# One of three q/k depthwise tiles in a single pass on four column tiles, with both ends of the kernel reordered

**Profiler page.** One profiled execution on the slowest core, in us unless ns is written; L12 is line 12 of the kernel. 1 busy time (PEld: TensorE's weight loads), 2 busy tenths in 40 slices (PEclk: granted clock), 3 DMA queues, 4 the chain that ended last, 5 costly groups with the idle time before them and its releaser, 6 DMA issues.

```text
span 800.5 us, 10995 instructions
## 1 busy us (share of the span) xinstructions
PE 699.7 (87%) x3994; PEld 373.2 (47%) x3994; DVE 493.6 (62%) x596; ACT 456.2 (57%) x1043; POOL 139.1 (17%) x122
## 2 busy tenths in 40 slices
PE   5747859999998989999999899999999899996781
PEld 4613235555554544645455346454545445554220
DVE  3263238576492388959593498695843787588254
ACT  1235418475766545768585835867676567555252
POOL 3000003020322110413131202122221110111131
PEclk9559869999999989999999989999999899999695
DMA  9213278547494466668677426282739234570336
GB/s 201 22 39 81 45 143 169 136 114 160 87 203 113 88 117 171 137 166 169 155 163 184 88 67 175 79 221 72 205 87 209 67 85 120 150 193 17 79 79 157
DMA packets 86300, 100.32 MB, mean 125 GB/s; under 512 B 13476, under 2 KB 63208, under 8 KB 86248
## 3 DMA queue, kind: packets, MB, share of 16 engines
q1 hardware_dynamic: 85552, 99.19, 53.8%
q10 hardware_dynamic: 696, 0.45, 0.3%
HBM read 35.11 MB, written 12.58 MB: 60 GB/s over the span
## 4 chain that ended last, share of the span: by engine, by line
PE 77%; ACT 7%; DVE 5%; issue 4%; POOL 4%; DMA 1%; ACTq 0%; POOLq 0%; DVEq 0%
PE slot L980 21%; PE slot L966 18%; PE stat L952 7%; PE gs L1005 6%; PE slot L962 6%; PE slot L993 5%; PE slot L1024 5%; PE slot L1020 5%; POOL gsum L403 2%; PE stat L946 2%; ACT z L471 1%; DMA qkT<-in_L_conv_wv_dram 1%; DVE xr L760 1%; ACT acc L561 1%; PE slot L913 1%
## 5 line engine op out<-in xcount | busy, mean ns | idle before, releaser
L980 PE MATMUL slot<-P,wdw 128*64 128x256 f32 x1536 | 181.9, 391 | 13.8 <-issue 13.8
L966 PE MATMUL slot<-z,wT 64*128 64x512 f32 x768 | 182.7, 616 | 6.3 <-DVE z L722 6.0
L748 DVE SCALAR_TENSOR_TENSOR vt<-Yv,dw_v,vt 128x1024 f32<-128x1024 f32 x128 | 171.5, 1340 | 0.0
L980 PEld LDWEIGHTS slot<-P,wdw 128*64 128x64 f32 x1536 | 109.3, 140 | 90.5 <-issue 43.6
L966 PEld LDWEIGHTS slot<-z,wT 64*128 64x128 f32 x768 | 72.3, 191 | 93.7 <-issue 85.5
L605 ACT ACTIVATE acc<-slot 128x1024 f32<-128x1024 f32 x48 | 49.2, 1026 | 113.9 <-PE slot L980 113.8
L748 DVE SCALAR_TENSOR_TENSOR vs<-Yv,dw_v,vs 128x512 f32<-128x512 f32 x128 | 110.3, 862 | 0.0
L403 POOL TENSOR_TENSOR gsum<-z 128x512 f32<-128x512 f32 x13 | 43.6, 3356 | 248.5 <-ACT z L471 248.5
L561 ACT ACTIVATE acc<-acc 128x256 f32<-128x256 f32 x192 | 77.4, 417 | 0.0
L525 ACT ACTIVATE Yq<-slot,bias 128x512 f32<-128x512 f32 x96 | 60.3, 685 | 0.0
L403 POOL TENSOR_TENSOR osq<-osq 128x512 f32<-128x512 f32 x14 | 23.9, 1704 | 206.1 <-ACT osq L577 206.1
(11 more groups left out here) (149 smaller groups left out, 747.9 us busy)
## 6 DMA issues: line engine op xcount, KB each, us to landing
P<-Yq SPq DMA_DIRECT2D x384, 132.0 KB, 3.2
xr<-in_x_dram SPq DMA_DIRECT2D x36, 384.0 KB, 6.7
out_dram<-xr SPq DMA_DIRECT2D x32, 384.0 KB, 6.8
z<-in_x_dram SPq DMA_DIRECT2D x28, 384.0 KB, 5.3
xs<-in_x_dram SPq DMA_DIRECT2D x24, 384.0 KB, 5.6
taps<-in_L_conv_dwq_dram SPq DMA_DIRECT2D x12, 2.2 KB, 2.2
taps<-in_L_conv_dwk_dram SPq DMA_DIRECT2D x12, 2.2 KB, 2.2
qkT<-in_L_conv_wq_dram ACTq DMA_DIRECT2D x1, 96.0 KB, 2.0
```

The lines of the kernel that those rows point to most:

```text
L748: nc.vector.scalar_tensor_tensor(out=o, in0=src, scalar=wcol, in1=o, op0=ALU.mult, op1=ALU.add).then_inc(tap_done if n == ROUNDS else tap_ ...
L966: last = nc.tensor.matmul(dst[:, HN * j:HN * j + HN], wT[half(j), g, 128 * t:128 * t + 128], zb[half(j), g, :], start=(g == 0), stop=(g == ...
L980: last = nc.tensor.matmul(dst[64 * i:64 * i + 64, PX * p:PX * p + PX], wdw[:, NG * t + g, dd, :], P3[t][:, g, :].rearrange("p (a e) -> p a ...
```

**Starting point.**

| | before |
|---|---|
| time, median of 3 runs | 800.69 us (798.46 to 801.4) |
| profiled execution | 802.24 us, span 800.5 us |
| mean granted TensorE clock | 0.924 of full |
| TensorE busy | 699.7 us (87%) |
| VectorE busy | 493.6 us (62%) |
| ScalarE busy | 456.2 us (57%) |
| GpSimd busy | 139.1 us (17%) |
| DMA moved | 100.32 MB, mean 125 GB/s |
| copies P3 <- Yq | 384 of 132.0 KB, 3.2 us from issue to landing (median) |

**Reference program.**

```
xn  = group_norm(x, 32 groups)            # over 6 channels x 64 x 64
xl  = layernorm over channels(xn) * ln1_w + ln1_b
q, k, v = dwconv3x3(conv1x1(xl, wq | wk | wv), dwq | dwk | dwv)   # zero padding
q, k = q, k / max(norm over the 4096 pixels, 1e-12)               # 8 heads of 24 channels
attn = softmax(q k^T * scale)             # 24 x 24 in each head
o   = attn v
out = x + layernorm over channels(o) * ln2_w + ln2_b
```

**Change tried.** Depthwise tile 0 (the first 128 channels of q and k) is laid out as 16 groups of 8 channels, each with sixteen shifted copies (four rows by four columns) on 128 rows. One matmul with 32 output columns then gives a group, and four groups stand side by side on four column tiles; the tile takes 16 copies instead of 8, and 60 small loads bring the depthwise weights instead of 24. Tiles 1 and 2 stay as they were. At the start the bias matmuls stand behind the first mean, VectorE's work is reordered, and the load of the next statistics stands behind the copies of a step. At the end the outputs of chunks 10 and 11 move into the last softmax; the outputs of chunks 12 to 15 each get buffers of their own, and a part of their evacuation moves from ScalarE to VectorE.

```diff
+ONE_PASS = (0,)
+CG1 = 8
+NG1 = 16
+COMBOS1 = [(s, e) for s in range(4) for e in range(4)]
+EARLY1 = [u for u in range(16) if COMBOS1[u][0] < 3]
+LATE1 = [u for u in range(16) if COMBOS1[u][0] == 3]
+REPS = [16 * len(COMBOS1) if t in ONE_PASS else REP for t in range(3)]
...
-PLAIN = ["o0", "o1", "d0", "gm", "var", "d1", "T0", "gv", "d2", "T1", "c0", "T2", "ovar", "c1", "c2", "mean", "gram", "c3", "c4"]
-SOFT = ["d0", "n", "var", "d1", "rk", "T0", "d2", "at", "T1", "c0", "T2", "o0", "c1", "o1", "c2", "ovar", "mean", "gram", "c3", "c4"]
...
+PLAIN = "o0 o1 d0 gm var d1 T0 gv d2 T1 c0 T2 ovar c1 c2 mean gram c3 c4"
+SOFT = "d0 n var d1 rk T0 d2 at T1 c0 T2 o0 c1 o1 c2 ovar mean gram c3 c4"
+ORDERS = {
+    -3: "mean",
+    -2: "var@0 mean@1 c0 c1 c2 var@1 c3 c4",
+    -1: "c0 mean c1 c2 var@2 c3 c4",
+    0: "d0 d1 T0 d2 T1 c0 T2 c1 c2 mean gram c3 c4",
+    CH - 2: "d0 d1 T0 d2 T1 T2 gram",
+    CH - 1: "d0 d1 T0 d2 T1 T2 gram",
+    CH: "n o0@10 rk o1@10 o0@11 at o1@11 ovar@10 ovar@11",
+    CH + 1: "o0@12 o1@12 o0@13 ovar@12 o1@13 o0@14 ovar@13 o1@14 o0@15 ovar@14 o1@15 ovar@15",
+}
...
-        P3 = [sb(f"P3_{t}", [128, NG, RUN]) for t in range(NQ)]
+        P3 = [sb(f"P3_{t}", [128, NG1 if t in ONE_PASS else NG, RUN]) for t in range(NQ)]
...
         def out_bufs(q):
 
-            if q in (CH - 3, CH - 1):
-                return z[:, 0], sq, rstd
-            return ow[:, :, :], osq, rstd2
+            return {11: (z[:, 0], sq[:, :, :], rstd[:, :]),
+                    12: (P3[0][:, 0:6].rearrange("p a b -> p (a b)")[:, 0:G3 * HN].rearrange("p (g n) -> p g n", g=G3),
+                         Yq[0][:, 0:2].rearrange("p a b -> p (a b)")[:, 0:G3 * HN].rearrange("p (g n) -> p g n", g=G3), gsum),
+                    13: (P3[1][:, 0:6].rearrange("p a b -> p (a b)")[:, 0:G3 * HN].rearrange("p (g n) -> p g n", g=G3),
+                         Yq[1][:, 0:2].rearrange("p a b -> p (a b)")[:, 0:G3 * HN].rearrange("p (g n) -> p g n", g=G3), rstd2[:, :]),
+                    14: (P3[2][:, 0:6].rearrange("p a b -> p (a b)")[:, 0:G3 * HN].rearrange("p (g n) -> p g n", g=G3),
+                         Yq[2][:, 0:2].rearrange("p a b -> p (a b)")[:, 0:G3 * HN].rearrange("p (g n) -> p g n", g=G3), rstd[:, :]),
+                    15: (ow[:, :, :], osq[:, :, :], gsum)}.get(q, (ow[:, :, :], osq[:, :, :], rstd2[:, :]))
+
+        def residual(q):
+            turned_flat = qkT[:, :, :, :].rearrange("p k q x -> p (k q x)")
+            return {12: wT[:, :, 0:HN],
+                    13: turned_flat[:, 0:G3 * HN].rearrange("p (g n) -> p g n", g=G3),
+                    14: turned_flat[:, G3 * HN:2 * G3 * HN].rearrange("p (g n) -> p g n", g=G3),
+                    15: xr[:, 0]}.get(q, xr[:, q % 2])
+
+        def v_sums(c):
+
+            whole = {14: xs[:, :, :], 15: z[:, 1]}.get(c)
+            if whole is not None:
+                return whole[:, 0:2].rearrange("p g n -> p (g n)"), whole[:, 2]
+            return vt[:, c % 4, :], vs[:, c % 4, :]
...
+        tap_loads = []
+        for t in range(NQ):
+            if t in ONE_PASS:
+                for a, z1, v in kernel_rows(CG1, NG1 * t, NG1):
+                    for u, (s, e) in enumerate(COMBOS1):
+                        for ro in range(2):
+                            if 0 <= s - ro <= 2:
+                                tap_loads.append((taps1[u:128:16, a:z1, ro, 3 - e:6 - e], v[:, :, s - ro, :]))
+            else:
+                for a, z1, v in kernel_rows(CG, NG * t, NG):
+                    for u, (s, cp) in enumerate(COMBOS):
+                        for ro in range(2):
+                            if 0 <= s - ro <= 2:
+                                tap_loads.append((taps[u:128:8, a:z1, ro, cp:cp + 3], v[:, :, s - ro, :]))
...
+                elif q == LATE_OUT:
+                    sp.wait_ge(conv_done, NT * CH)
+                elif q < CH - 1 and q > LATE_OUT:
+                    sp.wait_ge(gram_done, CH)
+                elif q == CH - 1:
+                    sp.wait_ge(stored[0], 32 * 6)
                 else:
                     sp.wait_ge(stored[q % 2], 32 * (q // 2))
-                load_x(xr[:, q % 2], q, xr_in[q % 2])
+                load_x(residual(q), q, residual_in(q)[0])
+
+            def store(q):
+                sp.wait_ge(fin_done, q + 1)
+                for j in range(2):
+                    sp.dma_start(pixels(out_v, q, j), residual(q)[half(j)]).then_inc(stored[q % 2], 16)
 
             def replicate(e, t, which):
 
-                for u in which:
+                if t in ONE_PASS:
+                    for u in ((EARLY1, LATE1, EARLY1 + LATE1)[which]):
+                        s, col = COMBOS1[u]
+                        at = (2 * (1 - s % 2) + 1 - col % 2) * PLANE + (s // 2) * QP + col // 2
+                        sp.dma_start(P3[t][u:128:16, :, 0:RUN - 1], Yq[t][:, e % 2, at:at + RUN - 1]).then_inc(rep_in[t], 16)
+                    return
+                for u in (EARLY, LATE, EARLY + LATE)[which]:
                     s, cp = COMBOS[u]
                     rp = 1 - s % 2
                     at = (2 * rp + cp) * PLANE + (s // 2) * QP
...
             for dst, src in tap_loads:
                 sp.dma_start(dst, src).then_inc(taps_in, 16)
 
-            for d in STEPS:
+            for d in range(FIRST_STEP, CH):
                 e = d + 1
                 for t in range(NQ):
-                    if rep_at(d):
+                    if in_range(e):
                         if e > 0:
                             sp.wait_ge(dw_done, NQ * (e - 1) + t + 1)
                         sp.wait_ge(evac_done, NT * e + t + 1)
-                        replicate(e, t, EARLY if e % 4 < 3 else EARLY + LATE)
-                    if t == 0 and stats_of(d + 1):
+                        replicate(e, t, 0 if e % 4 < 3 else 2)
+                    if t == 0 and d >= 0 and stats_of(d + 1):
                         load_stats(stats_of(d + 1))
-                if rep_at(d) and e % 4 < 3:
+                if in_range(e) and e % 4 < 3:
                     for t in range(NQ):
                         sp.wait_ge(evac_done, NT * (e + 1) + t + 1)
-                        replicate(e, t, LATE)
+                        replicate(e, t, 1)
+                if d < 0:
+                    load_stats(stats_of(d + 1))
                 if 4 <= d + 4 < CH:
                     load_z(d + 4)
-                if 0 <= d - 3 < CH:
+                if 0 <= d - 3 <= LATE_OUT:
                     load_residual(d - 3)
-                if out_at(d):
-                    q = d - 4
-                    sp.wait_ge(fin_done, q + 1)
-                    for j in range(2):
-                        sp.dma_start(pixels(out_v, q, j), xr[half(j), q % 2]).then_inc(stored[q % 2], 16)
+                if 0 <= d - 4 < LATE_OUT - 2:
+                    store(d - 4)
+            load_residual(CH - 3)
+            load_residual(CH - 2)
+            store(CH - 6)
+            load_residual(CH - 1)
+            for q in range(CH - 5, CH):
+                store(q)
...
-            def out_evacuate(d, h):
-                q = d - 4
-                ps = slot_of(d, f"o{h}")
+            def out_evacuate(tok):
+
+                _, h, q = tok
+                ps = slot_of(tok)
+                ob, squares, _ = out_bufs(q)
                 act.wait_ge(o_mm, 2 * q + h + 1)
-                late = q > CH - 4
-                ob, squares, _ = out_bufs(q)
-                if q > 0:
-                    act.wait_ge(fin_done, q - late)
+                if 0 < q < 11:
+                    act.wait_ge(fin_done, q)
+                elif q == 11:
+                    act.wait_ge(norm_done, NQ * CH)
+                elif q == CH - 1:
+                    act.wait_ge(fin_done, 11)
+                lead = int(q >= LATE_OUT and h == 0)
                 for i, g in enumerate(((0, 1), (2,))[h]):
-                    nc.scalar.activation(ob[:, g], ps[:, HN * i:HN * i + HN], ACT.Copy, scale=vec[:, g, 2:3])
-                if q > 0:
-                    act.wait_ge(ovar_done, q - late)
+                    if i >= lead:
+                        nc.scalar.activation(ob[:, g], ps[:, HN * i:HN * i + HN], ACT.Copy,
+                                             scale=1.0 if q >= LATE_OUT else vec[:, g, 2:3])
+                if 0 < q < 11:
+                    act.wait_ge(ovar_done, q)
                 n = HN * (2 - h)
-                nc.scalar.activation(squares[:, 2 * h:3 if h else 2].rearrange("p a n -> p (a n)"), ps[:, 0:n],
+                nc.scalar.activation(squares[:, 2 * h + lead:3 if h else 2],
+                                     ps[:, HN * lead:n].rearrange("p (a n) -> p a n", n=HN),
                                      ACT.Square).then_inc(o_done, 1)
...
             setup()
+            affine(0)
+            affine(1)
+            square(0)
+            biases()
             for d in STEPS:
...
             def finish(q):
+                ob, _, factor = out_bufs(q)
```

(239 more changed lines are left out.)

325 lines of the change are left out of this document (143 added, 182 removed).

**Effect.** New time over old: 1.147, so slower.

The changed kernel takes 918.36 us (median of 4 runs, 913.29 to 921.35) against 800.02 us before: a ratio of 1.147 (95% interval 1.141 to 1.154). It is 15% slower, where 758 us was forecast.

A forecast was written before the change was run, and what follows sets the result against it. The prediction took TensorE to set the pace in the middle, so a shorter depthwise stage would count nearly in full. Its terms 16 + 4 + 9 + 6 + 8 = 43 us gave 758 us, range 742 to 781.

The forecast's parts named there:

- the term for the extra copies: Middle: 32 copies a chunk instead of 24, on DMA engines at 0.67, lower the gain from 23 to 16 us.
- the gain of the single pass: Middle: a shorter depthwise tile 0 saves 1.4 us a chunk, 23 us over 16 chunks, of which 16 us are left.
- strongest objection: Middle: extra copies late in every chunk, 2.5 us more wait than matmuls save, 40 us in all, 814 us; chance slower 0.04.
- The single pass itself: Depthwise tile 0: one pass on four column tiles takes 2.1 us instead of 3.53, between 1.77 and 2.89 us.
- the biases off the chain: Start: bias matmuls (6.65 us) leave the chain but return partly ahead of the first variance, saving 4 us.
- copies no longer held behind a statistics load: Start: the 13.79 us gap before the first depthwise tile shrinks as the statistics load now follows the copies, saving 9 us.
- two outputs moved out of the last steps into the softmax: End: two outputs of 5.84 us go into the idle softmax; VectorE becomes the limit, so 6 of 12 us count.
- the outputs behind it: End, 52 us behind the attention: private buffers let four outputs overlap, but VectorE takes on more; 8 us saved.
- Both ends together: Start and end: the terms outside the middle save 27 us.

The follow-up runs named there:

- the ends alone: The changed kernel with no tile in one pass (all three tiles as before, 24 copies a chunk), both ends reworked: 766.43 us, ratio 0.958 to before.

**Why the forecast was wrong: the new copies were counted but taken to run at the pace of the old ones, and they had about half as many packets under way.**

**The outcome and its cause.** The kernel went from 800.0 to 918.4 us because the sixteen copies a chunk that fill the one-pass tile each write 8 destination rows instead of 16, and such copies have only about half as many packets under way (8.7 against 15.6) and moved 105 GB/s instead of 198. TensorE waited 121.6 us for copies, and 14.6 us more before the first tile. With the same copies, bytes and matmuls, but each of these copies written to 16 rows (the data then stand in the wrong rows, so it is a kernel for timing only), the kernel took 773.0 us and waited 2.6 us for copies: 145 us came back by the shape of the destination alone. The converse shows it too: with both ends reworked, no one-pass tile and the old number and size of copies, two of three tiles written to 8 rows took 829.3 us against 766.4 us with 16 rows.

**What is shown, and what is inferred.** Shown, in the moments in which only this tile's packets were under way: 8.7 in flight and 105 GB/s with 8 rows, 15.6 in flight and 198 GB/s with 16 rows, while one packet took about as long (86.0 against 78.2 ns). The packet records do not name their engine. With 16 rows about as many packets were under way as there are DMA engines, 15.6 for 16; by an estimate from these two counts, 8 rows kept about half of the engines at work. With 8 rows there were never more than 14 packets under way in those moments, though the copies are issued one behind the other. And where only the packets of 1056 bytes were under way, which go to 16 rows in all three kernels, 8 to 10 of them were in flight for 61% of the time in the changed kernel, 11% before and 6% with tile 0 copied to 16 rows. Both would follow if all copies of tile 0 shared one half of the engines and the other copies were held up there; that is an inference, and which engines worked no run here shows.

**The load, put right.** Between its first and its last depthwise matmul the changed kernel started 30720 packets of tile 0, 30768 of the other two tiles and 16636 of 2048 bytes for loads and stores. At their mean durations there (107.0, 99.7 and 164.3 ns) their packet time is 0.78 of what 16 engines have in 731 us, close to the shares of 0.74 to 0.84 in the windows from 160 to 800 us, and that looks like room. Their rates leave little. In the moments in which only packets of one size were under way they moved 105, 145 and 201 GB/s; by an estimate from these rates, as if each size went by itself, they need 307 + 225 + 170 = 702 us of the 731. With tile 0 copied to 16 rows the rates were 198, 185 and 229 GB/s; the same estimate gives 163 + 176 + 149 = 488 us of 599, and almost nothing waits.

**The step that failed: the term for the extra copies.** The forecast counted them (32 a chunk instead of 24) against a mean DMA share of 0.67 and took 7 us off the gain of the single pass, 16 us instead of 23. They cost 121.6 us of waits for copies, and the middle of the kernel grew by 116 us instead of shrinking. The count was right and harmless: 32 copies that all write 16 rows left 2.6 us of waits at a share of 0.87. What was not looked at is the first dimension of their destination, 8 where it had been 16. The forecast's own strongest objection named the event, copies late in every chunk, with 2.5 us a chunk more than the matmuls save and 814 us. Measured between first and last depthwise tile, a chunk took 8.2 us more than with both ends reworked and two passes (731.1 against 599.5 us over 16). So the event was named, at a third of its size and a chance of 0.04, but put down to the number of copies, which was not the cause.

**The single pass itself.** Four groups side by side do run at once. The forecast took 2.1 us for a one-pass tile against 3.53 us; it took 1.91 us when its copies were in time (32 records, granted clock 1.00), and 3.63 us behind an 18 us wait at clock 0.50. Nine of the sixteen ran as slowly in the changed kernel: its 512 records took 46.3 us, against 31.0 us with copies in time. Against the 3.60 us of two groups side by side, 1.91 us is a factor of 1.88.

**Its gain in the kernel was taken for granted.** The forecast let 16 us of it reach the end because TensorE was busy 97% of the middle. Even with copies in time, and even with tile 0's copies left out after the first chunk, nothing reached the end: the middle took 599.4 and 598.8 us against 599.5 us with two passes. TensorE's waits for channel sums and statistics took up most of it, 22 us of about 28 (16 times 1.7 us): 22.7 us of them in the middle with two passes, 44.7 us with one pass and the copies left out, 9.7 of the added 22.0 us behind VectorE's squares, 8.1 behind GpSimd's sum for the mean, 4.2 behind VectorE's group statistics. In a step of 39 us that could be followed through (39.07 us with one pass, 39.09 with two) GpSimd's sum began 1.7 us sooner, but took 8.3 us instead of 6.1 and ended at the same place. That other orders or another engine for this sum would let the gain through was not tried.

**The start.** The forecast gave 13 us: the biases off the chain, and copies no longer held behind a statistics load. With the ends alone the first depthwise tile came at 87.7 us instead of 109.9, 22 us: the gap of 13.8 us before it was gone (forecast 9), and the chain up to it was 8.3 us shorter (forecast 4). The biases did not leave that chain: their matmuls stand in it with 6.58 us behind the first mean, 6.65 us before; it was shorter because the first mean's matmul began at 35.0 instead of 44.0 us. SyncE's waits for the statistics before that tile, 53.3 us before, were 20.8 us. The one-pass tile then costs part of it: its small weight loads, 60 instead of 48, keep the issuing queue busy until 55.6 us, VectorE waits 7.9 us for the last of them, and the first tile comes at 95.5 us with tile 0 copied to 16 rows. In the changed kernel, with the first copies written to 8 rows, it comes at 111.7 us.

**The end.** The forecast gave 14 us: 6 for two outputs moved out of the last steps into the softmax, 8 for the outputs behind it. With the ends alone the last two steps took 50.3 us instead of 63.3, and the stretch from the last depthwise matmul to the end 76.7 us instead of 75.4, with those two outputs now inside: 11.7 us net. Both ends together are worth 33.2 us (799.6 to 766.4, timed side by side) against 27 forecast, the start more than forecast and the end a little less.

**What to carry to other kernels.**

When a copy's layout changes, look at the first dimension of its destination before its bytes: here halving the destination rows from 16 to 8 left about half as many packets under way and cost 145 us, while a third more copies, all to 16 rows, came with 2.6 us of waits. The mean DMA share hid this. Its sign here was a share as high at a lower rate: 0.82 at 139 GB/s in 160 us of the middle, against 0.87 at 183 GB/s with 16 rows. And a shorter stage on the busiest engine passed its gain on here only up to the next chain that was just in time: about 28 us less of depthwise matmuls left the middle at 598.8 us against 599.5. So follow that chain (here affine, GpSimd sum, mean) before counting the gain.

**What the runs showed of the hardware beyond that.**

- SyncE's issue of a copy, 0.60 us in the kernel before (median, at most 2.0), took up to 3.9 us in the changed kernel and up to 3.6 with two two-pass tiles copied to 8 rows, but no more than 2.0 with the ends alone and 1.7 with tile 0 copied to 16 rows. So single issues were slower in these two kernels, whose copies lagged (121.6 and 44.2 us of TensorE's waits for copies), and with them every load and store behind them in program order.
- The first addition of a channel sum on GpSimd (128 x 512 values) took 1.27 us wherever no depthwise tap of VectorE (its SCALAR_TENSOR_TENSOR) ran beside it, and 1.36 to 10.5 us wherever one did: 4.8 us with the ends alone and 5.6 us with one pass in the step above, 10.5 us beside the first chunk's tiles with tile 0 copied to 16 rows. That holds for all 52 of them in four kernels (before, ends alone, one pass with 16 rows, one pass without the copies). No run here took VectorE's work away, so it is shown by which of them ran together and not by a change.
